# A graph kernel's opening in another order: zeroing on ScalarE's queue, part of it in the message stage, edge test and plan without trips through memory

**Trace summary.** One profiled execution on the slowest core, in us unless ns is written; L12 is line 12 of the kernel. 1 busy time (PEld: TensorE's weight loads), 2 busy tenths in 40 slices (PEclk: granted clock), 3 DMA queues, 4 the chain that ended last, 5 costly groups with the idle time before them and its releaser, 6 DMA issues. The chain is left out here.

```text
span 7536.3 us, 105439 instructions
## 1 busy us (share of the span) xinstructions
PE 5185.5 (69%) x20221; PEld 2970.8 (39%) x20221; DVE 4240.0 (56%) x11933; ACT 1870.1 (25%) x4446; POOL 4586.1 (61%) x4338
## 2 busy tenths in 40 slices
PE   0256555555648888866664999677399977746997
PEld 0144344344435555544441444344144433322333
DVE  1244444444435555544447666344666659988998
ACT  0122222222223333322221222233122223321111
POOL 0377777777756666656651555777155567733555
PEclk9688888888889999988886999888699989978999
DMA  7444444444446666649982455688244559944554
GB/s 311 62 99 99 98 97 96 99 98 99 99 116 185 182 178 176 173 145 295 297 270 71 148 158 163 212 275 269 76 148 157 161 191 314 315 156 124 155 162 134
DMA packets 871029, 1256.16 MB, mean 167 GB/s; under 512 B 183834, under 2 KB 422874, under 8 KB 868595
## 3 DMA queue, kind: packets, MB, share of 16 engines
q1 hardware_dynamic: 561945, 772.63, 33.2%
q0 software_dynamic: 181984, 248.06, 14.7%
q10 hardware_dynamic: 127008, 234.48, 8.2%
HBM read 742.15 MB, written 560.34 MB: 173 GB/s over the span
## 5 line engine op out<-in xcount | busy, mean ns | idle before, releaser
L1714 POOL DMA_INDIRECT src_rows_g<-x_rows,gidx_g x1176 | 1214.6, 1033 | 450.4 <-issue 340.1
L2177 POOL DMA_INDIRECT x_rows<-rows_n,sidx_n x784 | 792.6, 1011 | 873.8 <-ACT node_scores L2252 545.6
L2208 PE MATMUL p_sum_n<-scaled_n,gat_f 128*128 128x512 f32 x2352 | 1077.2, 601 | 0.0
L757 POOL DMA_INDIRECT sums_out<-rev_rows,ridx x392 | 642.6, 1639 | 227.9 <-issue 148.2
L2291 DVE TENSOR_TENSOR scaled_n<-difference_n,p_wide_n 128x512 f32<-128x512 f32 x1176 | 726.5, 678 | 38.2 <-PE p_wide_n L2193 23.0
L2208 PEld LDWEIGHTS p_sum_n<-scaled_n,gat_f 128*128 128x128 f32 x2352 | 455.8, 194 | 579.7 <-issue 573.4
L2177 POOL DMA_INDIRECT out<-normal_n,sidx_n x392 | 385.7, 984 | 472.8 <-DVE normal_n L1173 376.4
L1408 POOL DMA_INDIRECT slot_rows<-new_rows,places x392 | 396.5, 1012 | 248.6 <-DVE places L1564 116.3
L2193 PE MATMUL p_wide_n<-pieces_n,sel 12*128 12x512 bf16 x1176 | 393.3, 386 | 223.5 <-DMA pieces_n<-pieces_table 132.8
L958 DVE TENSOR_TENSOR hidden<-hid,b_edge 128x256 f32<-128x256 f32 x392 | 166.5, 425 | 668.0 <-PE hid L850 668.0
L2242 ACT ACTIVATE new_t_n<-sums_t_n,bias_cols 128x512 f32<-128x512 f32 x294 | 212.2, 722 | 1215.3 <-DVE sums_t_n L2312 1215.3
(11 more groups left out here) (320 smaller groups left out, 10086.5 us busy)
## 6 DMA issues: line engine op xcount, KB each, us to landing
alone_in_g<-x_first_t SPq DMA_DIRECT2D x294, 256.0 KB
differences<-difference_g ACTq DMA_DIRECT2D x294, 256.0 KB
difference_n<-differences SPq DMA_DIRECT2D x294, 256.0 KB
ends_t_n<-nodes_t SPq DMA_DIRECT2D x294, 256.0 KB, 3.3
x_rows<-alone_rows_g ACTq DMA_DIRECT2D x196, 272.0 KB
hidden_before_t<-hid_cols SPq DMA_DIRECT2D x98, 512.0 KB, 3.6
hidden_before<-hidden_before_t SPq DMA_DIRECT2D x98, 512.0 KB, 3.6
nodes_t<-ends_next_n ACTq DMA_DIRECT2D x196, 256.0 KB
```

Of the source, the lines that this page charges most:

```text
L757: pool.indirect_dma_start(sums_out[:, :], bass.IndirectOffsetOnAxis(ap=ridx[:, half, k:k + 1], axis=0), rev_rows[:, half, k, :], None, com ...
L1714: pool.indirect_dma_start(rows[:, slot, c, :], None, x_rows[:, :], bass.IndirectOffsetOnAxis(ap=gidx[:, slot, c:c + 1], axis=0)).then_inc( ...
L2177: pool.indirect_dma_start(table[:, :], bass.IndirectOffsetOnAxis(ap=sidx[:, slot, c:c + 1], axis=0), normal[:, slot, c, :] if last else ro ...
L2208: mm = nc.tensor.matmul(p_sum[place][:, :], s.gat_f[:, layer, h * D:(h + 1) * D], scaled[:, place, h, :], start=False, stop=h == HEADS - 1)
```

**Timings so far.**

| what | value |
|---|---|
| median of three runs | 7551.44 us (7538.27 to 7554.63) |
| profiled execution | 7537.98 us, span 7536.3 us |
| busy: PE / DVE / ACT / POOL | 5185.5 / 4240.0 / 1870.1 / 4586.1 us |
| granted TensorE clock, mean | 0.886 |
| first gather of the message stage | 275.46 us after the span's start |
| DMA engines' busy share, 0 to 75 us / 160 to 275 us / 800 to 1200 us | 0.80 / 0.13 / 0.41 |

**Reference program.**

```python
src, dst                                   # 50,000 edges, 50,000 nodes; setup sorts the edges by dst
# layer 0: messages along and against each edge, summed by node, then an MLP
def _propagate(node_states, fi, ti, W1, b1, W2, b2):
    edge_inputs = jnp.concatenate([node_states[fi], node_states[ti]], axis=-1)
    h = jax.nn.relu(edge_inputs @ W1 + b1)
    messages = h @ W2 + b2
    return jax.ops.segment_sum(messages, ti, num_segments=node_states.shape[0])
agg = _propagate(x, src, dst, *msg) + _propagate(x, dst, src, *rev)
h = jax.nn.relu(jnp.concatenate([agg, x], axis=-1) @ upd_W1 + upd_b1)
x = _layernorm(x + x + h @ upd_W2 + upd_b2)
# then three GAT layers with 4 heads over the same edges and self loops, a skip product in each,
y = x
for i in range(3):
    g = gat_conv(y, src, dst, W[i], att_src[i], att_dst[i], bias[i])   # with self loops
    y = g + g @ skip_W[i] + skip_b[i]
    if i != 2:
        y = jax.nn.relu(y)
x = _layernorm(x + y)
```

**Change tried.** Zeroing is issued from ScalarE's queue and covers `sums_out` and the tail of `sums_in` only. `slot_rows` is cleared in the message stage, 512 rows a block, on SyncE's queue behind the store of the hidden values. The weights are loaded behind the plan, no longer ahead of the edges. Test and plan take the neighbours within a partition from the key tile itself, and those across partitions from two matmuls with shifted identities.

```diff
-def zero_tables(nc, first, late):
+def zero_tables(nc, s, tables):
...
-            @block.sync
-            def _(sp):
-                sp.wait_ge(q.cleared, 1)
-                for sem, tables in ((stored, first), (late_stored, late)):
-                    for table in tables:
...
-                            sp.dma_start(rows[:, c:c + n_cols], zeros[:, 0:n_cols]).then_inc(sem, 16)
+            @block.scalar
+            def _(act):
+                act.wait_ge(q.cleared, 1)
+                for table in tables:
...
+                        act.dma_start(rows[:, c:c + n_cols], zeros[:, 0:n_cols]).then_inc(stored, 16)
...
+def between_partitions(nc, pe, s, shifted, edge_cols):
+    nc.tensor.matmul(shifted[:, 0:1], s.down[:, :], edge_cols[:, 0:1], start=True, stop=True)
+    return nc.tensor.matmul(shifted[:, 1:2], s.up[:, :], edge_cols[:, 1:2], start=True, stop=True)
...
 def find_disorder
-                sp.dma_start(sorted_pairs.rearrange("(p t) w -> p t w", t=T), s.pairs[:, :, :]).then_inc(q.stored, 16)
-                sp.wait_ge(q.stored, 16)
-                sp.dma_start(before[0:1, 1:T, :], ...)
-                sp.dma_start(before[1:P, :, :], ...)
+                steps.then(v.tensor_tensor(rise[:, 1:T], key[:, 1:T], key[:, 0:T - 1], ALU.subtract))
+                dve.wait_ge(q.shifted, 1)
+                steps.then(v.tensor_tensor(rise[:, 0:1], key[:, 0:1], shifted[:, 0:1], ALU.subtract))
...
 def plan_segments
-                sp.dma_start(s.pairs[:, :, :], flat.rearrange("(p t) w -> p t w", t=T)).then_inc(q.loaded, 16)
-                sp.dma_start(before[0:1, 1:T, :], ...)
-                sp.dma_start(before[1:P, :, :], ...)
-                sp.dma_start(after[0:P - 1, :, :], ...)
-                sp.dma_start(after[P - 1:P, 0:T - 1, :], ...)
+                steps.then(v.tensor_tensor(same[:, 1:T], key[:, 1:T], key[:, 0:T - 1], ALU.is_equal))
+                steps.then(v.tensor_tensor(same[:, 0:1], key[:, 0:1], beside[:, 0:1], ALU.is_equal))
...
 def message_edges, store(i, half) on SyncE
                     sp.dma_start(before_cols[:, :, bass.ds((2 * i + half) * BLOCK, BLOCK)], hid_cols[:, half]
                                  ).then_inc(before_stored[half], 16)
+                    sp.dma_start(slots_of(slot_rows, 2 * i + half),
+                                 s.zeros[:, 0:4 * RW].rearrange("p (c w) -> p c w", c=4)).then_inc(s.late_stored, 16)
...
 def build
-            sums_zeroed = later.enter_context(zero_tables(nc, (sums_out, sums_in[SLOTS:ROWS, :]), (slot_rows,)))
-            load_weights(nc, s, w)
+            sums_zeroed = later.enter_context(zero_tables(nc, s, (sums_out, sums_in[SLOTS:ROWS, :])))
...
-            plan_segments(nc, s, sorted_pairs, slot_plan, goes_table)
+            plan_segments(nc, s, slot_plan, goes_table)
+            load_weights(nc, s, w)
             later.enter_context(slot_loads(nc, s, slot_plan, goes_table))
             sums_zeroed()
-            message_edges(nc, s, x, x_t, before_t, sums_in, sums_out)
+            message_edges(nc, s, x, x_t, before_t, sums_in, sums_out, slot_rows)
```

More of the change, by code:

```diff
@@ L109, in _ @@
             nc.gpsimd.memset(s.sel_f[:, :, :], 1.0).then_inc(q.filled, 1)
-            pool.wait_ge(q.filled, 10)
+            nc.gpsimd.memset(s.down[:, :], 0.0).then_inc(q.filled, 1)
+            nc.gpsimd.memset(s.up[:, :], 0.0).then_inc(q.filled, 1)
+            pool.wait_ge(q.filled, 12)
+            for shift, base in ((s.down, 1), (s.up, -1)):
+                nc.gpsimd.affine_select(out=shift[:, :], in_=shift[:, :], compare_op=ALU.not_equal, fill=1.0,
+                                        base=base, pattern=[[-1, P]], channel_multiplier=1)
             nc.gpsimd.affine_select(out=s.ident[:, :], in_=s.ident[:, :], compare_op=ALU.not_equal, fill=1.0,
@@ L152, in zero_tables @@
     late_stored = nc.alloc_semaphore("late_zeros_stored")
-    counts = {stored: 0, late_stored: 0}
+    count = 0
     with nc.sbuf_tensor("zeros", [P, part * W], F32) as zeros:
+        s.zeros, s.late_stored = zeros, late_stored
         with phase(nc, "zero", "cleared") as (block, q):
@@ L158, in _ @@
                 nc.vector.memset(zeros[:, :], 0.0).then_inc(q.cleared, 1)
-            @block.sync
-            def _(sp):
-                sp.wait_ge(q.cleared, 1)
-                for sem, tables in ((stored, first), (late_stored, late)):
-                    for table in tables:
[L165 to L168, removed]
-                            sp.dma_start(rows[:, c:c + n_cols], zeros[:, 0:n_cols]).then_inc(sem, 16)
-                            counts[sem] += 1
+            @block.scalar
+            def _(act):
+                nonlocal count
+                act.wait_ge(q.cleared, 1)
+                for table in tables:
+                    rows = table.rearrange("(p r) w -> p (r w)", p=P)
+                    width = rows.shape[1]
+                    for c in range(0, width, part * W):
+                        n_cols = min(part * W, width - c)
+                        act.dma_start(rows[:, c:c + n_cols], zeros[:, 0:n_cols]).then_inc(stored, 16)
+                        count = count + 1
         def first_done():
             with phase(nc, "zeroed") as (block, q):
-                @block.sync
-                def _(sp):
-                    sp.wait_ge(stored, 16 * counts[stored])
+                @block.scalar
+                def _(act):
+                    act.wait_ge(stored, 16 * count)
         yield first_done
[L179 to L182, removed]
     nc.clear_and_free_semaphores([stored, late_stored])
     nc.all_engine_barrier()
+def between_partitions(nc, pe, s, shifted, edge_cols):
+    nc.tensor.matmul(shifted[:, 0:1], s.down[:, :], edge_cols[:, 0:1], start=True, stop=True)
+    return nc.tensor.matmul(shifted[:, 1:2], s.up[:, :], edge_cols[:, 1:2], start=True, stop=True)
 def load_edges(nc, s, src, dst):
@@ L360, in _, with reload_pairs @@
                 pool.wait_ge(stored[half], ITERS * 64)
-def reload_pairs(nc, s, table):
-    with phase(nc, "reload", "loaded") as (block, q):
+def reload_pairs(nc, s, name, table):
+    with phase(nc, f"reload_{name}", "loaded") as (block, q):
         @block.sync
@@ L368, in _, with find_disorder @@
             sp.wait_ge(q.loaded, 16)
-def find_disorder(nc, s, sorted_pairs):
+def find_disorder(nc, s):
     with ExitStack() as ctx:
@@ L376, in sb @@
             return ctx.enter_context(nc.sbuf_tensor(name, shape, dt))
-        before = sb("order_before", [P, T, 2], I32)
         key = sb("order_key", [P, T])
-        key_before = sb("order_key_before", [P, T])
+        rise = sb("order_rise", [P, T])
+        edge_cols = sb("order_edge_cols", [P, 2])
         least = sb("order_least", [P, 1])
         least_row = sb("order_least_row", [1, 2])
+        shifted = ctx.enter_context(nc.psum_tensor("order_shifted", [P, 512], F32))
         row = ctx.enter_context(nc.psum_tensor("order_row", [P, 512], F32))
-        with phase(nc, "order", "padded", "stored", "loaded", "step", "turned") as (block, q):
-            @block.sync
-            def _(sp):
-                sp.dma_start(sorted_pairs.rearrange("(p t) w -> p t w", t=T), s.pairs[:, :, :]).then_inc(q.stored, 16)
-                sp.wait_ge(q.stored, 16)
[L389 to L393, removed]
+        with phase(nc, "order", "step", "cols_ready", "shifted", "least_ready", "turned") as (block, q):
             @block.vector
@@ L397, in _ @@
                 v = nc.vector
-                v.memset(before[:, :, :], -1).then_inc(q.padded, 1)
-                dve.wait_ge(q.loaded, 32)
                 steps = Steps(dve, q.step)
                 steps.then(v.tensor_copy(key[:, :], s.pairs[:, :, 0]))
-                steps.then(v.tensor_copy(key_before[:, :], before[:, :, 0]))
                 steps.wait()
-                steps.then(v.tensor_tensor(key[:, :], key[:, :], key_before[:, :], ALU.subtract))
+                steps.then(v.tensor_copy(edge_cols[:, 1:2], key[:, 0:1]))
+                v.tensor_copy(edge_cols[:, 0:1], key[:, T - 1:T]).then_inc(q.cols_ready, 1)
+                steps.then(v.tensor_tensor(rise[:, 1:T], key[:, 1:T], key[:, 0:T - 1], ALU.subtract))
+                dve.wait_ge(q.shifted, 1)
+                steps.then(v.tensor_tensor(rise[:, 0:1], key[:, 0:1], shifted[:, 0:1], ALU.subtract))
                 steps.wait()
-                steps.then(v.tensor_reduce(least[:, :], key[:, :], AX.X, ALU.min))
+                v.tensor_reduce(least[:, :], rise[:, :], AX.X, ALU.min).then_inc(q.least_ready, 1)
                 dve.wait_ge(q.turned, 1)
@@ L413, in _ @@
             def _(pe):
-                pe.wait_ge(q.step, 4)
+                pe.wait_ge(q.step, 2)
+                pe.wait_ge(q.cols_ready, 1)
+                between_partitions(nc, pe, s, shifted, edge_cols).then_inc(q.shifted, 1)
+                pe.wait_ge(q.least_ready, 1)
                 nc.tensor.transpose(row[0:1, 0:P], least[:, :], s.ident[:, :]).then_inc(q.turned, 1)
```

(39 more changed lines are left out.)

**After the run.** Faster: a run takes 0.9% less time than it did.

The changed kernel takes 7492.31 us (median of 5 runs, 7451.75 to 7499.89) against 7554.63 us (5 runs, 7538.27 to 7561.64): the ratio is 0.991, 95% interval 0.9881 to 0.9938. It is faster by about 62 us, little more than half of the 115 us that were forecast, and outside the range.

The account below looks back on a forecast made before the run. The prediction took the opening as one chain of phases and the message stage as set by GpSimd's issuing. It summed 7551 - 150 (opening) + 35 (longer scatter waits) = 7436 us, range 7390 to 7485.

Parts of the forecast that it names:

- the opening is one chain whose gain reaches the end: Opening: a chain of phases; what it loses comes off the end, unless the message stage gives it back.
- the forecast left the later stages as they are: Later stages: claimed to stay as they are, adding no term to the sum.
- test and plan take about 27 us without their trips: Opening: edge test and plan, without 53 us of trips through memory, claimed to take about 27 us.
- the weights 35 us: Opening: weights claimed to take about 35 us, because they no longer queue behind the slot_rows zeros.
- the start of the stage 7 us: End of the opening: starting the message stage claimed to take 7 us, with the first gather at about 125 us.
- Edges loaded by about 55, slowed by the zeros beside them: Opening: edges claimed loaded by about 55 us, after constants and zeros are issued by about 30 us.
- they would be written by about 90 us: Opening: 27 MB of sums_out zeros claimed to need about 71 us at 385 GB/s and hold nothing.
- the 150 us forecast for the opening: Opening: first gather claimed at about 125 us in place of 275.5, 150 us earlier.
- the clearing stores lengthen the waits between scatters: Message stage: clearing 278 KB a block claimed to lengthen scatter waits by 0.35 us a block, 35 us over 98 blocks.
- real waits: Message stage before the change: some 66 of 148 us lost by 274 scatters, about 1 us a block.
- The remark that small pieces add to the cost: Message stage: clearing claimed to add at best 0.7 us a block of engine time, more in small pieces.
- The way to the other side: Message stage: zero burst delays one scatter a block by 1.7 us, returning 165 us, ending about 7566 us; slower given 0.03.

**Why the prediction was right on the side and wrong on the size.**

The main cause of the gain is that edge test and plan no longer go through memory. From the edges in the tile to the last instruction of the plan it took 75.8 us before (191.83 to 267.66) and 21.8 us after (97.81 to 119.57). In the kernel before:

```profile
191.83 0.37 DVE L198 COPY pairs<-keys_in 128x392 int32<-128x392 int32 x1 [18.60 <-DMA srcs_in<-in_src]
...
267.66 0.34 DVE L556 SCALAR_TENSOR_TENSOR mask_last<-plan_rows,one,upper_in 128x128 f32<-128x128 f32 x1
```

With the trips put back alone the first gather of the message stage came 53.9 us later, the stage's last scatter 47.6 us later, and the time was 7527.97 us, which is only 0.3% under the kernel before. The other large move, the clearing of slot_rows from the opening into the message stage, pays little: with it undone alone the first gather came 62.7 us later and the stage was 43.5 us shorter, which leaves 19.2 us at the last scatter, and the time was 7493.34 us against 7492.31. The two together, 66.8 us, come to about the 63.4 us by which the last scatter is earlier than in the kernel before. The zeros' move to ScalarE's queue and the weights' place behind the plan were not undone by themselves, so what each of these gives by itself is not shown.

- That the opening is one chain whose gain reaches the end: right. First gather 114.5 us earlier, less 51.1 us in the stage, is 63.4 us at the last scatter, and the medians differ by 62. The close agreement is partly luck: the forecast left the later stages as they are, and their code is the same, but in the two profiled executions they differ by 25.3 us.
- That test and plan take about 27 us without their trips, the weights 35 us and the start of the stage 7 us: right. They took 22.8 us (97.8 to 120.6), 33.9 (120.6 to 154.5) and 6.5 (to 161.0).
- "Edges loaded by about 55, slowed by the zeros beside them": this step failed. They were in at 97.8 us. The forecast gave the zeros beside the loads some slowing, but otherwise let them hold nothing, because they would be written by about 90 us. They did end near 81, and up to then they held the edge loads, on which everything behind depends. The large loads have 127 rows and run on one DMA engine of 16: once the zeros have ended they show a DMA share of 0.06. With the loads ahead of the zeros they were awaited for 18.6 us in place of 67.2; split into 112 and 15 rows, with the zeros still beside them, for 27.1 us, and the edges were in at 57.6 us. This one term is 43 us too small, the others of the opening together 7 us too large, so 36 of the 150 us forecast for the opening did not come.
- That the clearing stores lengthen the waits between scatters, by 0.35 us a block or 35 us in all: the mechanism was right, the size off. The idle time ahead of a scatter rose from 0.55 to 0.67 us, four times a block, which is 0.49 us a block and 48 us in 98 blocks; the part of it that waits for the scatter before rose from 45.5 to 82.6 us in 1200 us of the stage. The stage as a whole grew by 51.1 us. The forecast also misread the room that was there: of the 148 us of idle time it put some 66, or 1 us a block, down to real waits, where the row names 49.8 us of waiting for the scatter before, or 0.73 us a block. With the clearing back in the opening the stage was 43.5 us shorter, so the clearing stores are shown to cost that much. It was then still 7.5 us longer than before, which no run explains; the six stages with clearing differ by 8.8 us among themselves (1934.9 to 1943.7). The remark that small pieces add to the cost was not borne out: with pieces four times as long the stage stayed at 1943.7 us.
- The way to the other side, that each block's burst of zeros delays a scatter by 1.7 us, did not come: the burst cost 0.44 us a block (43.5 us over 98), at most 0.52 (51.1 us).

Together 36 us in the opening and 16 us in the stage make up 52 of the 56 us between the forecast of 7436 us and 7492.31. The rest is less than the runs scatter (7451.75 to 7499.89).

That a transfer of 127 rows uses a single engine could have been read before the change: the stretches in which the kernel before waits for its edges, and then for its shifted copies of test and plan, show a DMA share of 0.06 each (windows of the kernel before; stretch, us, busy by engine, clock, share, GB/s):

```profile
176.00:192.00 16.00, 0.00 (x0) 0.00 (x0) 0.17 (x1) 0.00 (x0) 0.00 (x0) 0.50 0.06 23
196.00:214.00 18.00, 0.00 (x0) 0.00 (x0) 0.48 (x2) 0.00 (x0) 0.00 (x0) 0.50 0.06 23
224.00:257.00 33.00, 0.00 (x0) 0.00 (x0) 0.00 (x0) 0.00 (x0) 0.00 (x0) 0.50 0.06 24
```

The Trainium skill, page "DMA: Bandwidth & Descriptors", section "Why a DMA increments its semaphore by 16 and not by 1", states how many engines a transfer gets: the largest number up to 16 that divides the outermost dimension (of size over 1) of both its sides, with 127 partitions as an example of 1. This case's trace agrees, with 0.06 for these stretches; and with the trips put back, splitting each read of 127 rows into 112 and 15 took the test's wait from 19.8 to 5.0 us.

**What to carry to other kernels.**

A small load that begins a chain does not run freely beside a bulk write because it sits on another queue: cost it by the stretch in which it will run, and look at the DMA share while it runs alone. A share of 0.06 says that one engine of 16 carries it, and splitting its rows (112 and 15 in place of 127) may bring most of what a redesign brings: here, with the trips put back, 42 of the 54 us that they cost. Bulk work that is moved out of an opening into a stage with free DMA time is not free there if that stage hangs on the landing of single transfers; 278 KB a block gave back 43.5 of the 62.7 us that clearing slot_rows there, and no longer ahead of the edge loads, had saved.

**What the runs showed of the hardware that was not expected.**

- The issue itself is held. Beside the zeros on ScalarE's queue, SyncE stood 49.8 us at one load of 199 KB (127 rows of 392 numbers of four bytes) that followed another of the same shape, and 60.5 us where the zeros were twice as many; split into 112 and 15 rows, the same load took 2.3 us to issue, with the DMA engines just as full (426 GB/s). The Trainium skill, page "DMA: Bandwidth & Descriptors", section "Issuing engines are not separate DMA queues", says that transfers from any issuing engine end up on the same 16 DMA engines and interleave. The trace agrees, with 67.2 us of waiting for the edges beside the zeros of the other queue and 18.6 us without them.
- Clearing slot_rows in pieces of 544 or of 2176 bytes made no difference to the message stage (1941.3 and 1943.7 us).
- The time after the last scatter differs by up to 31 us between profiles of kernels that are alike there. No run tells why.
